# Reordered loads, relaid weights and a shared zero fill in the head of a two-layer adaLN transformer on eight cores

## The chip, the cores and the metric

One Trainium2 chip, eight cores. Every core runs the same program on its own sequence of 256 tokens and its own conditioning vector; the weights are the same for all, and no core speaks to another. The metric is the device time of the slowest core, in microseconds (us).

## What is computed

Two layers, each an attention and a feed-forward part, both with adaptive layer norm. x is [256, 256] on each core. The conditioning vector c (256 numbers) goes through silu and a 256 x 1536 matrix wmod; its six parts of 256 are shift, scale and gate for the attention and shift, scale and gate for the feed-forward part:

```
mod = silu(c) @ wmod                      # shift_a scale_a gate_a shift_b scale_b gate_b
h = layernorm(x) * (1 + scale_a) + shift_a
x = x + gate_a * attention(h)
h = layernorm(x) * (1 + scale_b) + shift_b
x = x + gate_b * feed_forward(h)
```

Layer 0 has 16-head attention with rotary embedding and a mixture of 16 experts of which each token takes six; layer 1 has differential attention and a gated feed-forward part of width 1024. All is float32.

## The kernel before

The program is written engine by engine, with semaphores by hand, and each engine's stream is in the order in which it stands in the code. The change lies in the head, from the first instruction to the projection of q, k and v of layer 0, and in the layout of two weights.

**Loads.** SyncE (SP) issues, in this order: cond (both layers' vectors); the shift part of wmod (columns 0 to 255 of both k halves, 256 KB, two pieces of 1 KB in each of 128 partitions); the scale part, the same; the query and key columns of w_qkv (512 KB, two pieces of 2 KB); the value columns (256 KB, two of 1 KB); the other four parts of wmod (1 MB); wo, the rest of the constants, small vectors, and the first 13 weight tiles of 384 KB (`weights_load`). ScalarE issues x (256 KB, one piece of 2 KB in each partition) and the first constants, with the identity for transposes (80 KB), ahead of its own work.

**VectorE.** It zeroes `warm`, sets `eps`, zeroes the unused half of `k_pad` for even and for odd heads (64 partitions x 2048 each), and then takes the layer norm of x (`norm_vector`: bn_stats L235, bn_aggr L239, xn L244), copies shift and 1 + scale out of PSUM (`modulation_vector`, L162 and L163) and makes the second half of h (`norm_vector_h`, L278).

**ScalarE.** silu of cond (L1676), a table load, logarithm and exponential for the reciprocal deviation (`norm_scalar_rstd`, L253 and L256), then the first half of h (`norm_scalar`, L271), and later the copies of q and k (L444).

**TensorE.** `keep_clock` (L106) multiplies the zero tile `warm` by itself; nobody reads the result. 14 of them open the program, then the shift products (`modulation_tensor`, L152, eight products of 128 x 64), two keep_clock products, the scale products (eight more), four transposes of xn (`norm_tensor`, L264), two keep_clock products, the projection (`qkv_tensor_project`, L307) and the turning of q and k (L433), then the attention, whose first scores are L549.

**GpSimd** zeroes the stacks of q and k and other tiles, splits six weight tiles into two parts each (L753, L759), and gates the output weights of layer 0 (`gate_weights`, L495).

`norm_scalar` and `norm_vector_h` wait for `mod_ready` (shift and scale copied) and `turned` (the transposes done); the projection waits for both halves of h, then for its weights.

Of the kernel before, what the change touches and what calls it, by code (L numbers as in the profile page):

```python
# [29 lines left out]
P = 128  # L30
T, D = 256, 256
BT = T // P
KD = D // P
# [34 lines left out]
MASKED = -1e30  # L68
A_MOD, A_GATE, B_MOD, B_GATE = 0, 2 * D, 3 * D, 5 * D

# [43 lines left out]
def modulation_parts(sb, sem):  # L114
    shared = Parts()
    shared.columns_done, shared.mod_ready, shared.gate_product, shared.gate_parts, shared.gate_sized, shared.gate_ready = (
        sem(f"{n}") for n in ("mod_columns_done", "mod_ready", "gate_product", "gate_parts", "gate_sized",
                              "gate_ready"))
    every = []
    for i in range(4):  # L120
        mo = Parts()
        mo.sems, mo.i, mo.layer, mo.part = shared, i, i // 2, "ab"[i % 2]
        mo.base = (A_MOD, B_MOD)[i % 2]
        mo.gate_base = (A_GATE, B_GATE)[i % 2]
        mo.gate_bank = (7, 6, 3, 3)[i]
        mo.columns_bank, mo.columns_at = ((6, 0), (0, 0), (6, 0), (1, 0))[i]
        mo.columns_in = sem(f"wmod{mo.layer}{mo.part}_in")
        mo.pieces = (1, 1, 2, 4)[i]
        mo.scale_in = sem("wmod0a_scale_in") if i == 0 else None
        mo.shift, mo.scale = (sb(f"{n}{mo.layer}{mo.part}", [P, KD], F32) for n in ("shift", "scale"))  # L130
        mo.gate = sb(f"gate{mo.layer}{mo.part}", [P, D], F32)
        every.append(mo)
    for i in range(4):

        every[i].gate_in, every[i].gate_pieces = every[i | 1].columns_in, every[i | 1].pieces
    return every
# [5 lines left out]
def modulation_tensor(pe, c, mo, first=0, last=2 * KD):  # L142

    pe.wait_ge(mo.columns_in, 16 * mo.pieces)
    if mo.i >= 2:

        pe.wait_ge(mo.sems.gate_sized, mo.i)
    for j in range(first, last):
        if j == KD and mo.scale_in is not None:
            pe.wait_ge(mo.scale_in, 16)  # L150
        for k in range(KD):
            mm = pe.matmul(c.ps[:, mo.columns_bank, mo.columns_at + COLS * j:mo.columns_at + COLS * (j + 1)],  # L152
                           c.wmod[:, k, mo.base + j * P:mo.base + (j + 1) * P],
                           c.cond_silu[:, mo.layer, k:k + 1].to_broadcast([P, COLS]), start=(k == 0), stop=(k == KD - 1))
    if last == 2 * KD:
        mm.then_inc(mo.sems.columns_done, 1)
# [10 lines left out]
def gate_tensor(pe, c, mo, first=0, last=KD):  # L167

    pe.wait_ge(mo.gate_in, 16 * mo.gate_pieces)
    pe.wait_ge(c.cond_wide_ready, 2)  # L170
    for k in range(first, last):
        mm = pe.matmul(c.ps[:, mo.gate_bank, 0:D], c.cond_wide[:, mo.layer, k, :],
                       c.wmod[:, k, mo.gate_base:mo.gate_base + D], start=(k == 0), stop=(k == KD - 1))
    if last == KD:
        mm.then_inc(mo.sems.gate_product, 1)
# [121 lines left out]
def qkv_tensor_project(pe, c, q):  # L297

    wait_h(pe, q.norm)
    pe.wait_ge(q.w_in, 16 * q.w_pieces)  # L300
    for n, (t, bank, at, lo, hi, done) in enumerate(q.products):
        if q.wv_in is not None and n == BT:
            pe.wait_ge(q.wv_in, 16)
        if q.gate is not None and bank == q.gate.gate_bank:
            pe.wait_ge(q.gate.sems.gate_sized, q.gate.i + 1)
        for k in range(KD):
            mm = pe.matmul(c.ps[:, bank, at:at + hi - lo], c.h[:, k, t * P:(t + 1) * P], c.w_qkv[:, k, lo:hi],  # L307
                           start=(k == 0), stop=(k == KD - 1))
        if done is not None:
            mm.then_inc(done, 1)  # L310
# [1157 lines left out]
def program(nc, args):  # L1468
    with ExitStack() as stack:
# [19 lines left out]
        c.cond_wide = sb("cond_wide", [P, 2, KD, P], F32)  # L1489
        c.wmod = sb("wmod", [P, KD, 6 * D], F32)  # L1490
        w_attn = sb("w_attn", [P, KD * QKV + GROUPS * D], F32)
        c.w_qkv = w_attn[:, 0:KD * QKV].rearrange("p (k n) -> p k n", k=KD)
        c.wo = w_attn[:, KD * QKV:].rearrange("p (f n) -> p f n", f=GROUPS)
# [98 lines left out]
        def _(sp):  # L1592
            sp.dma_start(c.cond[:], args.cond).then_inc(cond_in, 16)
            sp.dma_start(c.wmod[:, :, 0:D], args.wmod[0][:, :, 0:D]).then_inc(mo0a.columns_in, 16)
            sp.dma_start(c.wmod[:, :, D:2 * D], args.wmod[0][:, :, D:2 * D]).then_inc(mo0a.scale_in, 16)
            w_qkv0 = args.w_attn[0][:, 0:KD * QKV].rearrange("p (k n) -> p k n", k=KD)
            sp.dma_start(c.w_qkv[:, :, 0:512], w_qkv0[:, :, 0:512]).then_inc(q0.w_in, 16)
            sp.dma_start(c.w_qkv[:, :, 512:QKV], w_qkv0[:, :, 512:QKV]).then_inc(q0.wv_in, 16)
            sp.dma_start(c.wmod[:, :, 2 * D:], args.wmod[0][:, :, 2 * D:]).then_inc(mo0b.columns_in, 16)
            sp.dma_start(c.wo, args.w_attn[0][:, KD * QKV:]).then_inc(o0.wo_in, 16)  # L1600
# [12 lines left out]
            for t in range(EARLY_SPLITS + RAW_SLOTS, W_TILES):  # L1613
# [3 lines left out]
                if t in BESIDE:  # L1617
                    piece = slice(D * BESIDE.index(t), D * BESIDE.index(t) + D)
                    sp.dma_start(c.wmod[:, :, piece], args.wmod[1][:, :, piece])\
                        .then_inc(mo1a.columns_in if t in BESIDE[:2] else mo1b.columns_in, 16)  # L1620
# [9 lines left out]
        def _(pe):  # L1630
            pe.wait_ge(warm_set, 1)
            keep_clock(pe, c, 7, 14)
            pe.wait_ge(cond_silu_done, 1)
            modulation_tensor(pe, c, mo0a, 0, KD)
            keep_clock(pe, c, 7, 2)
            modulation_tensor(pe, c, mo0a, KD, 2 * KD)
            pe.wait_ge(consts_in, 16)
            norm_tensor(pe, c, norm0a)
            keep_clock(pe, c, 7, 2)
            qkv_tensor_project(pe, c, q0)  # L1640
            qkv_tensor_turn(pe, c, q0, 0, 6)
            pe.wait_ge(pads_set, 2)
            pe.wait_ge(fills, FILLS)
# [28 lines left out]
        def _(a):  # L1672
            a.dma_start(c.x[:], args.x).then_inc(x_in, 16)
            a.dma_start(c.consts[:, 0:C_FIRST], args.consts[:, 0:C_FIRST]).then_inc(consts_in, 16)
# [3 lines left out]
            a.wait_ge(eps_set, 1)  # L1678
            norm_scalar_rstd(a, c, norm0a)
            norm_scalar(a, c, norm0a)  # L1680
            for t in range(BT):
# [88 lines left out]
        def _(v):  # L1770
            v.memset(c.warm[:], 0.0).then_inc(warm_set, 1)  # L1771
            v.memset(c.eps[:], EPS).then_inc(eps_set, 1)
            for half in range(2):
                other = slice(64 * (1 - half), 64 * (1 - half) + 64)
                v.memset(c.k_pad[half][other, :, :].bitcast(F32), 0.0).then_inc(pads_set, 1)
            norm_vector(v, c, norm0a, lambda t: v.wait_ge(x_in, 16))
# [169 lines left out]
```

## Time and profile before

| | us |
|---|---|
| median of 3 runs | 184.86 (184.81 to 184.91) |
| the profiled execution | 185.03 |
| its span on the slowest core (7) | 183.2 |
| spans of the eight cores | 182.0 to 183.2 |
| busy on core 7: TensorE products / VectorE / ScalarE / GpSimd | 170.3 / 127.7 / 106.1 / 88.7 |

The profile is one execution; times in it count from the start of the core's span. A chain of waits goes back from the last instruction: at each step to what released it. A row of the timeline has the start, the length, engine, line, operation and tiles, and in brackets how long the engine sat idle before it and what ended that. In a table by stretch the last number is what the core's DMA engines moved in GB/s, and the one ahead of it their mean busy share.

### The profile page before, as it was taken

The page shows a single profiled execution, that of the slowest core. Times are in us where ns is not written, and L with a number is a line of the kernel's source. Part 1 is how long each engine was busy: PE and PEld are TensorE (multiplying, and loading weights), DVE is VectorE, ACT ScalarE, POOL GpSimd, SP SyncE. Part 2 cuts the span into 40 slices and gives each one's busy share as a digit, 9 for nine tenths or more (in the row PEclk, how much of TensorE's full clock was granted, in tenths as well). Part 3 has the DMA queues.
Part 4 walks back from the last instruction along what each step waited for, and adds up shares of the span by engine and source line. Part 5 has one row for each costly group of instructions (what it writes and reads, how often), then busy time and mean ns, then how long its engine had stood idle before and what let it go on. Part 6 is the DMA issues. An engine that isn't in the chain of part 4 may idle for free.

```text
span 183.2 us, 3901 instructions; the slowest of 8 cores (182.0 to 183.2 us)
## 1 busy us (share of the span) xinstructions
PE 170.3 (93%) x1359; PEld 135.1 (74%) x1359; DVE 127.7 (70%) x351; ACT 106.1 (58%) x231; POOL 88.7 (48%) x95
## 2 busy tenths in 40 slices
PE   7798999899899999999999999898999888999991
PEld 2355897546499999999999797564665555789991
DVE  5628796764779999777768888798554676645543
ACT  4316958594367676677775439717568872154340
POOL 8601899550008888888884066654455830000000
PEclk9999999999999999999999999999999999999999
DMA  4899985270002799989740000000000000000001
GB/s 115 210 304 311 314 285 178 88 263 0 0 0 82 177 293 214 316 236 301 192 124 4 0 2 0 0 1 6 1 4 1 4 0 2 4 2 0 4 0 57
DMA packets 9123, 18.74 MB, mean 102 GB/s; under 512 B 1392, under 2 KB 4240, under 8 KB 9104
## 3 DMA queue, kind: packets, MB, share of 16 engines
q1 hardware_dynamic: 8816, 18.15, 33.6%
q10 hardware_dynamic: 288, 0.34, 0.6%
q8 instruction: 11, 0.18, 0.4%
q14 instruction: 8, 0.07, 0.1%
HBM read 18.19 MB, written 0.26 MB: 101 GB/s over the span
## 4 chain that ended last, share of the span: by engine, by line
PE 73%; ACT 8%; DVE 7%; DMA 5%; issue 4%; SPq 1%; POOL 1%; DVEq 0%; ACTq 0%; POOLq 0%
PE ps L819 24%; PE ps L873 12%; PE ps L1183 6%; DMA wmod<-in_wmod 4%; PE ps L106 3%; PE ps L307 3%; PE ps L152 2%; PE ps L595 2%; PE ps L1172 2%; PE ps L608 2%; PE ps L549 2%; PE ps L583 2%; PE ps L1133 2%; PE ps L1216 2%; PE ps L433 2%
## 5 line engine op out<-in xcount | busy, mean ns | idle before, releaser
L759 POOL TENSOR_TENSOR w_lo<-w_raw,w_hi 128x768 fp32r<-128x768 f32 x30 | 55.5, 1852 | 29.1 <-ACT w_hi L751 21.5
L819 PE MATMUL ps<-q_rows,w_hi 128*128 128x256 f32 x240 | 44.5, 284 | 0.0
L819 PEld LDWEIGHTS ps<-q_rows,w_hi 128*128 128x128 f32 x240 | 37.4, 192 | 0.4 <-issue 0.4
L819 PE MATMUL ps<-q_rows,w_lo 128*128 128x256 f32 x120 | 33.7, 283 | 0.0
L873 PE MATMUL ps<-w_hi,q_rows 128*128 128x256 f32 x120 | 25.9, 286 | 0.0
L751 ACT ACTIVATE w_hi<-w_raw 128x768 fp32r<-128x768 f32 x24 | 20.1, 846 | 7.3 <-PE ps L873 7.3
L819 PEld LDWEIGHTS ps<-q_rows,w_lo 128*128 128x128 f32 x120 | 23.0, 192 | 0.0
L873 PEld LDWEIGHTS ps<-w_hi,q_rows 128*128 128x128 f32 x120 | 20.5, 191 | 0.2
L884 ACT ACTIVATE probs<-ps 128x256 f32<-128x256 f32 x30 | 11.5, 384 | 12.3 <-PE ps L819 12.3
L106 PE MATMUL ps<-warm 128*128 128x512 bf16 x53 | 17.1, 422 | 1.3 <-DVE warm L1771 1.3
L1445 POOL TENSOR_SCALAR_AFFINE_SELECT probs<-probs 128x256 f32<-128x256 f32 (+1 forms) x24 | 11.7, 490 | 13.3 <-ACT probs L1286 13.2
L1286 ACT ACTIVATE probs<-ps 128x512 f32<-128x512 f32 x24 | 13.7, 584 | 6.0 <-PE ps L1172 5.3
L903 DVE TENSOR_TENSOR probs<-probs,ps 128x256 f32<-128x256 f32 x30 | 12.4, 414 | 6.3 <-ACT probs L884 6.3
L873 PE MATMUL ps<-w_lo,q_rows 128*128 128x256 f32 x60 | 16.8, 283 | 0.0
L916 DVE TENSOR_TENSOR q_rows<-ps,q_rows 128x256 fp32r<-128x256 f32 x22 | 9.3, 422 | 5.5 <-ACT q_rows L897 5.3
L695 DVE TENSOR_REDUCE maxima<-ps 128x2 f32<-128x512 f32 x16 | 10.5, 688 | 2.3 <-PE ps L549 2.2
L1338 DVE TENSOR_REDUCE unit_maxima<-ps 128x2 f32<-128x512 f32 x16 | 10.4, 684 | 1.9 <-PE ps L1135 1.4
L873 PEld LDWEIGHTS ps<-w_lo,q_rows 128*128 128x128 f32 x60 | 11.5, 192 | 0.0
L307 PE MATMUL ps<-w_attn,h 128*128 128x256 f32 (+2 forms) x48 | 10.9, 383 | 0.3 <-ACT h L271 0.3
L665 ACT ACTIVATE probs<-ps 128x512 f32<-128x512 f32 x16 | 9.0, 594 | 3.3 <-PE ps L583 3.2
L307 PEld LDWEIGHTS ps<-w_attn,h 128*128 128x128 f32 x48 | 7.9, 190 | 3.6 <-issue 1.9
L908 DVE TENSOR_TENSOR ps<-probs,ps 128x256 f32<-128x256 f32 x22 | 9.4, 429 | 0.8
(175 smaller groups left out, 341.7 us busy)
## 6 DMA issues: line engine op xcount, KB each, us to landing
w_raw<-in_w_tiles SPq DMA_DIRECT2D x30, 384.0 KB, 5.0
wmod<-in_wmod SPq DMA_DIRECT2D x8, 256.0 KB, 5.5
w_attn<-in_w_attn SPq DMA_DIRECT2D x3, 512.0 KB, 8.2
wmod<-in_wmod SPq DMA_DIRECT2D x1, 1024.0 KB, 11.3
w_attn<-in_w_attn SPq DMA_DIRECT2D x1, 768.0 KB, 8.0
x_tokens<-in_x ACTq DMA_DIRECT2D x1, 256.0 KB, 3.1
w_attn<-in_w_attn SPq DMA_DIRECT2D x1, 256.0 KB, 8.3
q_rows<-max_rows SPq DMA_DIRECT2D x16, 2.0 KB
```

The costliest lines, as they stand in the source:

```text
L106: pe.matmul(c.ps[:, bank, :], c.warm[:, 0:P], c.warm[:, :], start=True, stop=True)
L307: mm = pe.matmul(c.ps[:, bank, at:at + hi - lo], c.h[:, k, t * P:(t + 1) * P], c.w_qkv[:, k, lo:hi], start=(k == 0), stop=(k == KD - 1))
L695: v.tensor_reduce(c.maxima[h // PER_GROUP][:, :, h:h + 1], ps[:, row0_bank(h), :].rearrange("p (q k) -> p q k", q=BT), AX.X, ALU.max).then ...
L751: eng.activation(w.hi[t % W_SLOTS][:], w.raw[:, t % RAW_SLOTS, :], ACT.Copy).then_inc(w.hi_done, 1)
L759: g.tensor_tensor(w.lo[t % W_SLOTS][:], w.raw[:, t % RAW_SLOTS, :], w.hi[t % W_SLOTS][:].bitcast(F32), ALU.subtract)\
L819: mm = pe.matmul(c.ps[:, up_bank(n), part * T:(part + 1) * T], a[:, at:at + P], b[:, k, :], start=(first and e == 0), stop=(last and e == ...
L873: mm = pe.matmul(c.ps[:, y_bank(t), 0:D], a[:, n % 2, t * P:(t + 1) * P], b[:, 2 * KD * P:], start=(n == m.first and e == 0), stop=(n == m ...
L884: a.activation(c.silu[:, n % 2, :], c.ps[:, up_bank(n), 0:T], ACT.Silu).then_inc(m.sems.silu_done, 1)
L903: v.tensor_tensor(c.act[:, n % 2, :], c.silu[:, n % 2, :], c.ps[:, up_bank(n), T:2 * T], ALU.mult)\
L1183: mm = pe.matmul(ps[VT * j:VT * (j + 1), bank, at + first:at + T], of(kt), probs, start=(kt == 0), stop=(kt == 1), skip_group_check=True)
L1286: a.activation(c.probs[:, m % PROB_SLOTS, :], ps[:, key_bank(m), :], ACT.Exp, scale=SCALE).then_inc(o.exp_done, 1)
L1445: g_.affine_select(out=at, in_=at, compare_op=ALU.is_ge, fill=0.0, base=0, pattern=[[0, count], [1, P]], channel_multiplier=-1).then_inc(o ...
```

## The change

x moves from ScalarE's queue to SP's, behind cond. wmod is laid out by part on the host and in SBUF (`[P, 6, KD, D]` instead of `[P, KD, 6 * D]`), so that a part is one piece of 2 KB in each partition; w_qkv is laid out as a query-and-key block (one piece of 4 KB) and a value block (one of 2 KB). On TensorE the first keep_clock run has 12 products instead of 14, the two between shift and scale products go, the transposes and their wait come ahead of the scale products, and three keep_clock products instead of two stand ahead of the projection. VectorE zeroes only one of the two halves of `k_pad`; ScalarE zeroes the other with four copies of 64 x 512 of `warm`, between the reciprocal deviation and h, and TensorE waits for five fills instead of two ahead of the attention.

```diff
-A_MOD, A_GATE, B_MOD, B_GATE = 0, 2 * D, 3 * D, 5 * D
+A_MOD, A_GATE, B_MOD, B_GATE, PARTS = 0, 2, 3, 5, 6
...
-                           c.wmod[:, k, mo.base + j * P:mo.base + (j + 1) * P],
+                           c.wmod[:, mo.part_of + j // KD, k, (j % KD) * P:(j % KD + 1) * P],
...
-                       c.wmod[:, k, mo.gate_base:mo.gate_base + D], start=(k == 0), stop=(k == KD - 1))
+                       c.wmod[:, mo.gate_part, k, :], start=(k == 0), stop=(k == KD - 1))
...
-            mm = pe.matmul(c.ps[:, bank, at:at + hi - lo], c.h[:, k, t * P:(t + 1) * P], c.w_qkv[:, k, lo:hi],
+            mm = pe.matmul(c.ps[:, bank, at:at + hi - lo], c.h[:, k, t * P:(t + 1) * P],
+                           c.w_qkv[lo // BANK][:, k, lo % BANK:lo % BANK + hi - lo],
                            start=(k == 0), stop=(k == KD - 1))
...
-        c.wmod = sb("wmod", [P, KD, 6 * D], F32)
+        c.wmod = sb("wmod", [P, PARTS, KD, D], F32)
...
-        c.w_qkv = w_attn[:, 0:KD * QKV].rearrange("p (k n) -> p k n", k=KD)
+        c.w_qkv = [w_attn[:, KD * lo:KD * hi].rearrange("p (k n) -> p k n", k=KD) for lo, hi in ((0, BANK), (BANK, QKV))]
...
         def _(sp):
             sp.dma_start(c.cond[:], args.cond).then_inc(cond_in, 16)
-            sp.dma_start(c.wmod[:, :, 0:D], args.wmod[0][:, :, 0:D]).then_inc(mo0a.columns_in, 16)
-            sp.dma_start(c.wmod[:, :, D:2 * D], args.wmod[0][:, :, D:2 * D]).then_inc(mo0a.scale_in, 16)
-            w_qkv0 = args.w_attn[0][:, 0:KD * QKV].rearrange("p (k n) -> p k n", k=KD)
-            sp.dma_start(c.w_qkv[:, :, 0:512], w_qkv0[:, :, 0:512]).then_inc(q0.w_in, 16)
-            sp.dma_start(c.w_qkv[:, :, 512:QKV], w_qkv0[:, :, 512:QKV]).then_inc(q0.wv_in, 16)
-            sp.dma_start(c.wmod[:, :, 2 * D:], args.wmod[0][:, :, 2 * D:]).then_inc(mo0b.columns_in, 16)
+            sp.dma_start(c.x[:], args.x).then_inc(x_in, 16)
+            sp.dma_start(c.wmod[:, 0, :, :], args.wmod[0][:, 0, :, :]).then_inc(mo0a.columns_in, 16)
+            sp.dma_start(c.wmod[:, 1, :, :], args.wmod[0][:, 1, :, :]).then_inc(mo0a.scale_in, 16)
+            sp.dma_start(w_attn[:, 0:KD * BANK], args.w_attn[0][:, 0:KD * BANK]).then_inc(q0.w_in, 16)
+            sp.dma_start(w_attn[:, KD * BANK:KD * QKV], args.w_attn[0][:, KD * BANK:KD * QKV]).then_inc(q0.wv_in, 16)
+            sp.dma_start(c.wmod[:, 2:, :, :], args.wmod[0][:, 2:, :, :]).then_inc(mo0b.columns_in, 16)
...
-                    piece = slice(D * BESIDE.index(t), D * BESIDE.index(t) + D)
-                    sp.dma_start(c.wmod[:, :, piece], args.wmod[1][:, :, piece])\
+                    part = BESIDE.index(t)
+                    sp.dma_start(c.wmod[:, part, :, :], args.wmod[1][:, part, :, :])\
...
             pe.wait_ge(warm_set, 1)
-            keep_clock(pe, c, 7, 14)
+            keep_clock(pe, c, 7, 12)
             pe.wait_ge(cond_silu_done, 1)
             modulation_tensor(pe, c, mo0a, 0, KD)
-            keep_clock(pe, c, 7, 2)
-            modulation_tensor(pe, c, mo0a, KD, 2 * KD)
             pe.wait_ge(consts_in, 16)
             norm_tensor(pe, c, norm0a)
-            keep_clock(pe, c, 7, 2)
+            modulation_tensor(pe, c, mo0a, KD, 2 * KD)
+            keep_clock(pe, c, 7, 3)
             qkv_tensor_project(pe, c, q0)
             qkv_tensor_turn(pe, c, q0, 0, 6)
-            pe.wait_ge(pads_set, 2)
+            pe.wait_ge(pads_set, 5)
...
         def _(a):
-            a.dma_start(c.x[:], args.x).then_inc(x_in, 16)
             a.dma_start(c.consts[:, 0:C_FIRST], args.consts[:, 0:C_FIRST]).then_inc(consts_in, 16)
...
             norm_scalar_rstd(a, c, norm0a)
+            a.wait_ge(warm_set, 1)
+            for piece in range(4):
+                a.activation(c.k_pad[1][0:64, 2 * piece:2 * piece + 2, :],
+                             c.warm[0:64, :].rearrange("p (j n) -> p j n", j=2), ACT.Copy).then_inc(pads_set, 1)
             norm_scalar(a, c, norm0a)
...
-            for half in range(2):
-                other = slice(64 * (1 - half), 64 * (1 - half) + 64)
-                v.memset(c.k_pad[half][other, :, :].bitcast(F32), 0.0).then_inc(pads_set, 1)
+            v.memset(c.k_pad[0][64:P, :, :].bitcast(F32), 0.0).then_inc(pads_set, 1)
...
-        return _np.concatenate([halves(qkv).reshape(128, -1), halves(wo).reshape(128, -1)], axis=1)
+        return _np.concatenate([halves(m).reshape(128, -1) for m in (qkv[:, 0:512], qkv[:, 512:768], wo)], axis=1)
+
+    def by_part(m):
+        return halves(m).reshape(128, 2, 6, 256).transpose(0, 2, 1, 3)
...
-    args.wmod = [give("wmod0", halves(a["L0_wmod"])), give("wmod1", halves(a["L1_wmod"]))]
+    args.wmod = [give("wmod0", by_part(a["L0_wmod"])), give("wmod1", by_part(a["L1_wmod"]))]
```

## Rows read from the trace of the kernel before

**Rows 1.** Span and mean granted TensorE clock of each core.
```profile
core 0: 182.6 us, clock 1.000
...
core 7: 183.2 us, clock 0.998
```

**Rows 2.** Chain of waits of core 7, 0 to 21 us: start, length, what.
```profile
1.99 7.08 DMA wmod<-in_wmod
...
9.20 1.08 PE ps L152 x8
10.28 0.46 PE ps L264 x4
...
10.82 0.58 ACT h L271
...
11.48 3.69 PE ps L307 x8
```

**Rows 3.** Chain of waits of core 0, 0 to 12 us.
```profile
1.26 5.65 DMA wmod<-in_wmod
...
7.04 1.08 PE ps L152 x8
8.11 0.43 PE ps L106 x2
8.54 0.84 PE ps L152 x8
9.38 0.46 PE ps L264 x4
...
9.93 0.57 ACT h L271
```

**Rows 4.** Timeline of GpSimd on core 7, 17 to 62 us.
```profile
38.66 2.81 POOL L495 TENSOR_TENSOR w_attn<-w_attn,gate0a 128x256 f32<-128x256 f32 x4 [3.82 <-DVE gate0a L205]
```

**Rows 5.** Timeline of core 7, 0 to 12 us.
```profile
0.80 0.41 ACTq L1673 DMA_DIRECT2D x_tokens<-in_x  x1
...
1.25 0.70 SPq L1594 DMA_DIRECT2D wmod<-in_wmod  x1
1.26 5.08 PE L106 MATMUL ps<-warm 128*128 128x512 bf16 x14 [1.26 <-DVE warm L1771]
...
3.95 1.76 DVE L1775 MEMSET k_pad<- 64x2048 f32 x1 [0.48 <-issue]
...
5.64 0.68 DVE L235 BATCH_NORM_STATS2 ln_stats<-x_tokens 128x6 f32<-128x256 f32 x2
...
6.89 0.33 ACT L256 ACTIVATE ln_rstd<-ln_log_var 128x1 f32<-128x1 f32 x2
7.11 0.80 DVE L244 TENSOR_SCALAR ln_xn<-x_tokens,ln_moments,ln_rstd 128x256 f32<-128x256 f32 x2 [0.46 <-ACT ln_rstd L256]
...
10.39 0.15 DVE L163 TENSOR_SCALAR scale0a<-ps 128x2 f32<-128x2 f32 x1
```

**Rows 6.** DMA issues of cores 7, 6 and 7: size each, us from issue to landing.
```profile
x_tokens<-in_x ACTq DMA_DIRECT2D x1, 256.0 KB, 3.1
...
wmod<-in_wmod SPq DMA_DIRECT2D x1, 256.0 KB, 5.8
...
w_attn<-in_w_attn SPq DMA_DIRECT2D x1, 512.0 KB, 8.2
```

**Rows 7.** Two stretches on core 7, then two on core 0.
```profile
4.00:9.07 5.07, 3.84 (x18) 1.75 (x16) 3.38 (x7) 1.98 (x5) 3.39 (x10) 1.00 0.81 203
8.00:12.00 4.00, 2.47 (x16) 1.78 (x17) 1.17 (x5) 0.57 (x1) 0.00 (x0) 1.00 0.99 291
...
4.00:7.89 3.89, 3.30 (x16) 1.63 (x15) 3.37 (x7) 1.76 (x5) 3.40 (x10) 1.00 0.77 207
8.00:12.00 4.00, 3.67 (x22) 2.33 (x20) 1.17 (x5) 0.57 (x1) 0.00 (x0) 1.00 0.98 319
```

**Rows 8.** ScalarE's copies: L444 by source on core 7, L751 on the page.
```profile
L444 ACT ACTIVATE k_pad<-ps x6: 592/592/593, 18.9 to 23.2; 64x512 fp32r<-64x512 f32 x6
...
L751 ACT ACTIVATE w_hi<-w_raw 128x768 fp32r<-128x768 f32 x24 | 20.1, 846 | 7.3 <-PE ps L873 7.3
```

More of the change, by code:

```diff
@@ L122, in modulation_parts @@
         mo.sems, mo.i, mo.layer, mo.part = shared, i, i // 2, "ab"[i % 2]
-        mo.base = (A_MOD, B_MOD)[i % 2]
-        mo.gate_base = (A_GATE, B_GATE)[i % 2]
+        mo.part_of = (A_MOD, B_MOD)[i % 2]
+        mo.gate_part = (A_GATE, B_GATE)[i % 2]
         mo.gate_bank = (7, 6, 3, 3)[i]
```

## The prediction

> **What bounds the kernel now.** I read the spans of the cores first, then the chain of waits of the slowest core and of a typical one, then the order of work and the transfers in the first 12 us, where the change lies. The time is that of the slowest core, and the cores don't agree: 183.2 us on core 7, 182.6 on core 0 [rows 1]. The difference arises in the head. On core 7 the chain goes through the scale half of the modulation weights: issued at 1.99, landed 7.08 later at 9.07, then eight products, the transposes, and ScalarE's half of h at 10.82 [rows 2]. On core 0 that half was no limit: the shift half landed at 6.91, and eight products, two keep_clock products, eight products and the transposes ran without a gap until h at 9.93 [rows 3]. From h to the end of the span it is 172.4 us on core 7 (183.2 less 10.82) and 172.7 on core 0. So what follows h is a chain of fixed length, and a microsecond saved ahead of h on the slowest core is a microsecond of the result, as long as nothing else comes late. The one engine that runs off this chain, GpSimd, has room: before it gates the output weights it waits 3.8 us for VectorE [rows 4].
>
> The profiled execution took 185.03 us, 1.83 more than its span and 0.17 more than the median, 184.86. I work against 185.03 and leave the 0.17 as a margin for the six cores that I don't work out. About 0.2% (0.37 us) is what a measurement of this kernel can tell from no change.
>
> **The change, part by part.**
>
> *Issue.* x leaves ScalarE's queue and becomes second on SP's. Its issue took 0.41 us, that of a modulation half 0.70 [rows 5]. With 0.41 for each issue of 128 rows and the gaps of 0.05 as now, x goes out at 1.25, the shift half at 1.7, the scale half at 2.15 (1.99 before), the query and key weights at about 2.6, as before. The constants go out first on ScalarE's queue, 0.4 us earlier; they aren't late now and won't be.
>
> *Landing of x.* Not shown in this place, so bounded. From below: it landed 3.1 us after its issue on the other queue [rows 6], which gives 4.35. From above: the transfer that now holds this place, the shift half, took up to 5.8 us (core 6) [rows 6], which gives 7.05. I take 4.4: x is one piece of 2 KB in each partition, as in its own row, and only the 2 KB of cond lie ahead of it; the half that took 5.8 shared the engines with x.
>
> *Landing of the halves.* What lies ahead of the scale half is the same (cond, x, constants, shift half, itself, some 850 KB); only pieces of 1 KB become pieces of 2 KB. While the 1 KB pieces moved, from 4.00 to the landing of the scale half, core 7 had 203 GB/s and core 0 207; from 8 to 12 us, with larger pieces, 291 and 319 [rows 7]. Lower bound of the gain: none. Upper bound: the early stretch runs at the later rate. I take the upper one: in the early stretch the transfer engines were busy 0.81 and 0.77 of the time, later 0.99 and 0.98 [rows 7], so they weren't full but fed too slowly, which fits a price for each piece. Then on core 7 the scale half lands at 4 + 5.07 x 203/291 = 7.54 instead of 9.07, and on core 0 the shift half lands at 4 + 2.91 x 207/319 = 5.9 instead of 6.91. The Trainium skill, page "DMA: Bandwidth & Descriptors", section "Specifications", puts the smallest transfer for full rate at 512 B; by it pieces of 1 KB lose nothing, the halves would land when they do now, and the sum would be that of the first rival below. The rates of rows 7 speak against it, though the slow stretch is also the first one of eight cores that all start to load.
>
> *VectorE.* One of two zero fills of 1.76 us goes. Now the second starts at 3.95 and holds the statistics until 5.64, though x is there at 3.9 [rows 5, 6]; after, the fill ends at 3.5 and x at 4.4 is what ends last. From the statistics to both halves of xn it is 2.27 us (5.64 to 7.91) [rows 5], so xn is whole at 6.75 instead of 7.91.
>
> *ScalarE.* Four fills of 64 x 512 stand between the reciprocal deviations and h. Nearest row: copies into the same tile and shape, 0.59 us each, 2.4 with their gaps [rows 8]. A fill can hardly cost less than half of that or more than a copy of 128 x 768 from SBUF, 0.85 [rows 8]; I take 0.6 and a start in every 0.61. The deviations are done 1.58 us after the statistics start (5.64 to 7.22) [rows 5], so at 6.0, and the fills at 8.4. They cost nothing as long as h is ready no sooner; if x lands after 4.7, they are what h waits for, and each us of x costs a us.
>
> *TensorE.* Warm-up: 14 products end at 6.34 on core 7; two less, at 0.21 each as the pair on core 0 took 0.43, end at 5.9 [rows 5, 3]. Then the shift products (1.08), the transposes (0.46), the scale products (0.84 to 1.08); the pair of keep_clock products between, 0.43, is gone [rows 3]. On core 0: shift half at 5.9, products from 6.05 to 7.1 (xn has been whole since 6.75, so the transposes don't wait), transposes to 7.6, scale products to 8.45. From the last product to h it was 0.54 on core 7, because the transposes lay between (10.28 to 10.82), while VectorE had shift and scale ready at 10.54 [rows 2, 5]. With the transposes in front only the two small copies remain, 0.26, and 0.05 to start: h at 8.75 instead of 9.93. On core 7: transposes at 7.4, scale half at 7.54, products from 7.68 to 8.76, h at 9.1 instead of 10.82. If xn were late, the scale products would now stand behind the transposes that wait for it. The three keep_clock products after them (0.64) lie beside the copies and h (0.3 + 0.57) and cost nothing.
>
> *What is next.* The projection needs the query and key weights, which landed at 10.82 on core 7 (2.62 + 8.2) [rows 6], 0.66 ahead of its start at 11.48 [rows 2]. With the same 1.53 gained they land at 9.3; the projection could start at 9.1 + 0.66 = 9.75. They stay hidden, but with 0.45 to spare. The wait for five fills instead of two is met ten us later. The parts of layer 1 load 20 us and more ahead of their use: nothing.
>
> *Sum.* The slowest core's h moves from 10.82 to 9.1, 1.7 us: 185.03 - 1.7 = **183.3**.
>
> **The rivals.**
>
> *The layout brings no rate.* The scale half lands at 9.07 plus the 0.16 of its later issue, h at 9.23 + 0.14 + 1.08 + 0.31 = 10.76 on the slowest core, and what the other cores gain isn't seen: 184.9, no change. For it: the early loads meet those of seven other cores, whatever their pieces. Against it: the engines were idle a fifth of that stretch [rows 7]. Chance 0.12.
>
> *The query and key weights become the bound.* The halves come earlier, but these weights, already in 2 KB pieces, land at 10.82 as now, and the projection starts at 10.9 instead of 11.48: 184.45. Chance 0.09.
>
> *x behind cond, and the fills behind x: slower.* Place: ScalarE's queue, deviations, then fills, then h. Price: h = landing of x + 0.05 + 1.58 + 2.4. It is slower than before when x lands after 6.8, 5.5 us after its issue. The shift half in this place took up to 5.8, the scale half behind it 7.08 [rows 2, 6]; at 7.08 x lands at 8.33, h comes at 12.4 and the time is 186.6; halfway between 5.8 and 7.08 it is 185.9. Against it: x took 3.1 with the same number of rows. Chance 0.07.
>
> **How the numbers follow.** The forecast has 0.70; its own range is 182.6 (every core like core 0 after the change, h at 8.75 and the 0.17 of the median gained, with some rate above my bound) to 184.0 (half of the gain in rate, or x at 5.8). The range to 184.6 takes in the second rival and leaves out the first and the third and a little of each end. Chances: faster 0.70 + 0.09 and a little of what is unnamed, 0.80; same, the first rival, 0.12; slower, the third, 0.08.
>
> **What would show it.** Right: statistics start between 4.2 and 4.7; the scale half lands before 7.7 on the slowest core; h on ScalarE between 8.6 and 9.3 on every core; the projection 0.66 behind it; from h to the end still 172.4 to 172.7. Wrong: a rate near 205 GB/s from 4 to 8 us still (layout); the projection waiting for its weights (second rival); h starting right behind the last fill with shift and scale long there (third); or a tail longer than 172.7, which would mean that something behind h was not of fixed length.

## The result and the profile after

The changed kernel takes 186.72 us (median of four runs, 185.96 to 187.13) beside 184.86 for the kernel before (184.81 to 184.91): a ratio of 1.009, 95% interval 1.0059 to 1.0121. It is slower, by some 0.9%; the forecast was 183.3. Where below a run stands far above the rest (204.94, 200.89, 204.15), cores of one die ran at a lower clock throughout; the ratios leave such runs out, and with them two (187.27 and 187.57) that show only the effect told here, so these two ratios are a little too low.

The profiled execution took 187.13 us. First the spans of its cores, with the mean granted TensorE clock; rows 1 have two cores of before.

```profile
core 0: 182.2 us, clock 0.995
core 1: 182.2 us, clock 1.000
core 2: 182.5 us, clock 0.997
core 3: 185.1 us, clock 0.982
core 4: 182.8 us, clock 1.000
core 5: 182.5 us, clock 0.994
core 6: 185.4 us, clock 0.981
core 7: 183.9 us, clock 0.989
```

Five cores stand at 182.2 to 182.8, within the 182.0 to 183.2 of before. Cores 3, 6 and 7 are longer, and they alone have a clock under 0.99. In the other three runs of the changed kernel it is other cores (0 and 1; 1 and 2; 4, 5 and 6), again those with 0.982 to 0.989; no run is without some.

The page of the slowest core, 6, has in its second part the clock in 40 equal slices of 4.6 us; the table by stretch of the same core shows the place (the clock is the third number from the end).

```profile
PEclk9859999999999999999999999999999999999999
```

```profile
6.00:8.00 2.00, 0.37 (x2) 0.40 (x3) 1.13 (x2) 1.96 (x4) 1.49 (x9) 0.90 1.02 317
8.00:10.00 2.00, 2.00 (x11) 2.00 (x11) 0.00 (x0) 0.00 (x0) 0.00 (x0) 0.50 1.04 328
...
12.00:14.00 2.00, 2.00 (x6) 0.70 (x4) 1.17 (x5) 0.56 (x1) 0.00 (x0) 0.50 0.92 304
14.00:16.00 2.00, 2.00 (x6) 0.94 (x5) 0.00 (x0) 0.31 (x1) 0.00 (x0) 0.89 1.00 332
```

From 8 to 14 us the granted clock is 0.50, the lower of the two levels, 1.2 GHz instead of 2.4, through shift products, transposes, scale products and the start of the projection. Nothing later in the page is under 9. What the engine did before, in the timeline of core 6:

```profile
1.26 4.20 PE L106 MATMUL ps<-warm 128*128 128x512 bf16 x12 [1.26 <-DVE warm L1774]
...
7.63 1.94 PE L152 MATMUL ps<-cond_silu,wmod 128*128 128x64 f32 x8 [2.17 <-DMA wmod<-in_wmod]
...
9.36 1.06 PE L264 MATMUL ps<-consts_t,ln_xn 128*128 128x128 f32 x4
...
10.22 1.81 PE L152 MATMUL ps<-cond_silu,wmod 128*128 128x64 f32 x8
...
12.32 0.56 ACT L271 ACTIVATE h<-ps,shift0a,scale0a 128x256 f32<-128x256 f32 x1 [4.36 <-DVE scale0a L163]
...
13.10 1.70 PE L307 MATMUL ps<-w_attn,h 128*128 128x512 f32 x2
```

And of core 0, where the clock held:

```profile
1.26 5.19 PE L106 MATMUL ps<-warm 128*128 128x512 bf16 x12 [1.26 <-DVE warm L1774]
...
5.50 1.62 DVE L244 TENSOR_SCALAR ln_xn<-x_tokens,ln_moments,ln_rstd 128x256 f32<-128x256 f32 x2 [0.46 <-ACT ln_rstd L256]
5.52 2.17 ACT L1681 ACTIVATE k_pad<-warm 64x512 fp32r<-64x512 bf16 x4
...
6.97 1.08 PE L152 MATMUL ps<-cond_silu,wmod 128*128 128x64 f32 x8 [0.52 <-DMA wmod<-in_wmod]
...
7.89 0.61 PE L264 MATMUL ps<-consts_t,ln_xn 128*128 128x128 f32 x4
...
8.33 1.00 PE L152 MATMUL ps<-cond_silu,wmod 128*128 128x64 f32 x8
...
9.63 0.56 ACT L271 ACTIVATE h<-ps,shift0a,scale0a 128x256 f32<-128x256 f32 x1 [1.94 <-DVE scale0a L163]
```

The twelve keep_clock products take 5.19 us on core 0 and 4.20 on core 6: at the lower level one takes 0.43, at the upper 0.21, so the run is the shorter the earlier the clock rises. On core 6 it ended at 5.46, and the shift half of wmod came at 7.50. TensorE sat idle for 2.17 us, and then the clock fell: shift products 1.94 instead of 1.08, transposes 1.06 instead of 0.61, scale products 1.81 instead of 1.00. On cores 3 and 7 the idle gap was 1.90 and 1.52; on the five others 0.18 to 1.16. On core 7 the products right behind the gap still ran at the upper level, and the fall came with the scale products:

```profile
7.78 1.08 PE L152 MATMUL ps<-cond_silu,wmod 128*128 128x64 f32 x8 [1.52 <-DMA wmod<-in_wmod]
...
8.69 0.61 PE L264 MATMUL ps<-consts_t,ln_xn 128*128 128x128 f32 x4
...
9.13 1.72 PE L152 MATMUL ps<-cond_silu,wmod 128*128 128x64 f32 x8
```

What it costs: from the start of the shift products to h it is 4.69 on core 6 and 2.66 on core 0, 2.03 more. From h to the end core 6 needs 173.1 (185.4 less 12.32), the five undisturbed cores 172.4 to 172.9, so some 0.5 more goes in the projection. By these numbers core 6 would have had h at 10.29 at full clock, and a span of 182.8: in this execution the fall costs it 2.6 us. Core 7 would then have been the slowest, with h at 10.44 (7.78 and 2.66) and a span of some 182.9. So by this estimate the rest of the change has gained some 0.3 on the slowest core's 183.2 [rows 1], and the runs below that keep the clock don't show even that.

That this is so little has a reason of its own, the landings. The shift half landed at 6.6 to 7.6 on the eight cores (before: 6.0 to 7.0), the scale half at 7.7 to 8.4 (before: 7.3 to 9.1); their means are 7.15 and 8.03, before 6.62 and 8.00. The half that everything waits for came later, not earlier. The rates, with the transfer share ahead of them, in the tables by stretch of cores 6 and 7:

```profile
core 6: us, PE busy (x) PEld busy (x) DVE busy (x) ACT busy (x) POOL busy (x), PEclk, DMA share, GB/s
4.00:6.00 2.00, 1.46 (x6) 0.39 (x4) 1.24 (x5) 1.10 (x6) 2.00 (x2) 1.00 0.59 111
...
core 7: us, PE busy (x) PEld busy (x) DVE busy (x) ACT busy (x) POOL busy (x), PEclk, DMA share, GB/s
4.00:6.00 2.00, 2.00 (x6) 0.60 (x4) 0.10 (x1) 0.59 (x1) 2.00 (x2) 1.00 0.73 166
6.00:8.00 2.00, 0.47 (x4) 0.25 (x3) 1.48 (x6) 1.16 (x6) 1.39 (x9) 1.00 0.92 307
```

Two stretches, as before: 111 to 201 GB/s from 4 to 6 us on the eight cores (mean 161; before 118 to 182, mean 154), and 257 to 337 from 6 to 8 (mean 307; before 274). Pieces of twice the size have not lifted the slow stretch, and x now stands ahead of the shift half in it.

### The profile page after: what moved, and what is told of

It reads as the page before. It is cut to its first block, busy times and chain, and to the rows that moved or that the text cites. A ratio compares the mean times of both kernels' runs of the same rounds, so it can differ in the third digit from the quotient of the medians.

```text
span 185.4 us, 3893 instructions; the slowest of 8 cores (182.2 to 185.4 us)
## 1 busy us (share of the span) xinstructions
PE 171.9 (93%) x1351; PEld 137.2 (74%) x1356; DVE 126.5 (68%) x350; ACT 108.2 (58%) x235; POOL 88.8 (48%) x95
## 4 chain that ended last, share of the span: by engine, by line
PE 75%; ACT 7%; DVE 7%; DMA 4%; issue 3%; POOL 1%; SPq 1%; DVEq 0%; ACTq 0%; POOLq 0%
PE ps L820 23%; PE ps L874 12%; PE ps L1184 6%; PE ps L152 4%; PE ps L106 4%; DMA wmod<-in_wmod 3%; PE ps L307 3%; PE ps L596 2%; PE ps L1173 2%; PE ps L609 2%; PE ps L550 2%; PE ps L1134 2%; PE ps L584 2%; PE ps L1217 2%; PE ps L264 2%
## 5 line engine op out<-in xcount | busy, mean ns | idle before, releaser
L1287 ACT ACTIVATE probs<-ps 128x512 f32<-128x512 f32 x24 | 13.7, 584 | 6.0 <-PE ps L1173 5.3
L106 PE MATMUL ps<-warm 128*128 128x512 bf16 x45 | 15.0, 434 | 1.4 <-DVE warm L1774 1.3
L152 PE MATMUL ps<-cond_silu,wmod 128*128 128x64 f32 x64 | 9.8, 305 | 2.2 <-DMA wmod<-in_wmod 2.2
L152 PEld LDWEIGHTS ps<-cond_silu,wmod 128*128 128x128 f32 x64 | 9.6, 226 | 2.7 <-issue 2.6
L307 PE MATMUL ps<-w_attn,h 128*128 128x256 f32 (+2 forms) x48 | 11.5, 396 | 0.0
```

Source lines behind the costliest of these rows:

```text
L106: pe.matmul(c.ps[:, bank, :], c.warm[:, 0:P], c.warm[:, :], start=True, stop=True)
L1287: a.activation(c.probs[:, m % PROB_SLOTS, :], ps[:, key_bank(m), :], ACT.Exp, scale=SCALE).then_inc(o.exp_done, 1)
```

## The experiments

They ask two things: is it the fall of the clock that makes the change slower, and what would bring the halves earlier. Medians of the kernel before beside the experiments are 184.93 to 184.95.

**More keep_clock products.** The changed kernel with a longer first run, so that no gap is left:

```diff
-            keep_clock(pe, c, 7, 12)
+            keep_clock(pe, c, 7, 20)
```

> The changed kernel with 20 keep_clock products at the start instead of 12. Theory A (the clock): on cores 3, 6 and 7 TensorE sat idle for 1.90, 2.17 and 1.52 us between the warm-up and the shift products, the granted clock fell after that, and the products and the projection ran at half speed; on the other five cores the idle time was at most 1.16 us and the clock stayed. The eight further products bridge that gap: no core shows a clock below 0.99, h is made between 9.6 and 10.3 on every core, and the time is that of the five undisturbed cores of the changed kernel, 182.0 to 182.8 of span, 184.1 to 184.7. Theory B (the loads and the fills): x behind cond lands up to 5.75 and the shift half up to 7.6, and the fills on ScalarE stand before h; more keep_clock products change nothing in that, and the time stays at 186 to 187.

Measured: 185.21 us (184.76 to 185.69, ten runs), ratio 1.0012 [0.9997, 1.0027]. In all ten runs every core's mean clock is 0.996 or more. The loss of 0.9% is gone, so it was the clock. But the run is now the bound, as the timeline of core 0 shows:

```profile
1.26 7.36 PE L106 MATMUL ps<-warm 128*128 128x512 bf16 x20 [1.26 <-DVE warm L1774]
8.46 1.00 PE L152 MATMUL ps<-cond_silu,wmod 128*128 128x64 f32 x8
```

The shift half was there at 6.8; the products wait for no transfer but for the warm-up, which ends at 8.6 where the clock rises late (7.2 on the core where it rises first). h comes at 9.93 to 11.04.

**As many as before, in the places of before.**

```diff
-            keep_clock(pe, c, 7, 12)
+            keep_clock(pe, c, 7, 14)
             pe.wait_ge(cond_silu_done, 1)
             modulation_tensor(pe, c, mo0a, 0, KD)
+            keep_clock(pe, c, 7, 2)
```

> The changed kernel with the keep_clock products of before at the two places where some were taken away: 14 at the start instead of 12, and 2 behind the shift products. Theory A: the idle time ahead of the shift products is 0.43 us shorter, 1.7 on a core like core 6, so the clock falls on fewer cores than before, though perhaps not on none: 184.3 to 186.5, and in each run the slowest core is one whose mean clock is below 0.99 if the time is above 185. Theory B: 186 to 187, and slow cores with a mean clock of 0.995 and more.

Measured: 185.02 us (184.71 to 185.63, ten), 1.0006 [0.9993, 1.0019]; clock 0.994 or more everywhere, h at 9.81 to 10.75. With the clock kept, everything else in the change together comes to nothing that can be told from no change. Which of the two places keeps it this run doesn't say; in the run with 20 none stand between the halves, and the clock is kept too.

**The TensorE stream alone.** The kernel before, with its loads, layout and fills, and only this edit:

```diff
-            keep_clock(pe, c, 7, 14)
+            keep_clock(pe, c, 7, 12)
             pe.wait_ge(cond_silu_done, 1)
             modulation_tensor(pe, c, mo0a, 0, KD)
-            keep_clock(pe, c, 7, 2)
-            modulation_tensor(pe, c, mo0a, KD, 2 * KD)
             pe.wait_ge(consts_in, 16)
             norm_tensor(pe, c, norm0a)
-            keep_clock(pe, c, 7, 2)
+            modulation_tensor(pe, c, mo0a, KD, 2 * KD)
+            keep_clock(pe, c, 7, 3)
```

> The kernel before with the changed TensorE stream alone: 12, 0 and 3 keep_clock products and the transposes ahead of the scale products; all loads, layouts and fills as before. Theory A: the shift half lands at 5.95 to 7.05 here, up to 0.5 us sooner than in the changed kernel, and the warm-up ends at 5.4 to 6.4, so the gap is 1.0 to 1.6 us where the clock rises early: the clock falls on some core in some runs, 184.5 to 186.5. Theory B: the TensorE stream is harmless, h comes 0.2 to 0.6 us sooner, 184.2 to 184.7, and no core below 0.99.

Measured: 184.96 us (184.18 to 187.27, ten), 0.9996 [0.9977, 1.0015]. In three of the ten runs a clock fell: 187.27 (cores 0 and 6, 0.982), 185.55 (core 2, 0.986), 185.50 (core 7, 0.989); the other seven lie at 184.18 to 185.09. So the stream alone brings the fall, though seldom: with x on ScalarE's queue and the old layout the shift half landed at 5.9 to 7.3, and in the profiled run no gap was over 1.43.

**x back on ScalarE's queue,** all else as changed:

```diff
-            sp.dma_start(c.x[:], args.x).then_inc(x_in, 16)
...
+            a.dma_start(c.x[:], args.x).then_inc(x_in, 16)
             a.dma_start(c.consts[:, 0:C_FIRST], args.consts[:, 0:C_FIRST]).then_inc(consts_in, 16)
```

> The changed kernel with x back on ScalarE's queue, ahead of the constants. x lands at 3.6 to 4.5 on all cores (it did so before) instead of 3.9 to 5.75. Theory A: the shift half still lands after 6.2 and the warm-up still ends at 5.4 where the clock rises early, so the clock still falls on some cores: 185.5 to 187. Theory B: what x and the fills delayed comes back: 184.0 to 184.8, and all cores with a clock of 0.99 or more.

Measured: median 187.25 us (184.69 to 204.94, ten), 1.0068 [1.0031, 1.0106]; a clock fell in eight of the ten, in the run of 184.69 none did. The queue of x isn't what brings the fall. The profiled run shows why it stays: neighbouring cores part the early stretch very unevenly. Its table by stretch:

```profile
core 6: us, PE busy (x) PEld busy (x) DVE busy (x) ACT busy (x) POOL busy (x), PEclk, DMA share, GB/s
4.00:6.00 2.00, 1.83 (x6) 0.50 (x4) 1.46 (x5) 1.99 (x7) 2.00 (x2) 1.00 0.66 113
...
core 7: us, PE busy (x) PEld busy (x) DVE busy (x) ACT busy (x) POOL busy (x), PEclk, DMA share, GB/s
4.00:6.00 2.00, 2.00 (x6) 0.61 (x4) 1.48 (x5) 1.95 (x7) 2.00 (x2) 1.00 0.82 229
```

All even cores had 110 to 160 GB/s there, and their shift half at 7.4 to 7.8; all odd ones 204 to 257, and theirs at 5.6 to 6.0. The odd cores' h at 8.77 to 9.22 (spans 181.1 to 181.6) is what I had forecast for all eight; the even cores' gaps were 1.23 (clock kept), 1.53, 2.02 and 2.08 (fallen).

**The layout alone.** The changed kernel with TensorE's stream, x and the fills as before, so that the new layout of the weights is all that is left of the change:

```diff
-            sp.dma_start(c.x[:], args.x).then_inc(x_in, 16)
...
-            keep_clock(pe, c, 7, 12)
+            keep_clock(pe, c, 7, 14)
...
-            for piece in range(4):
...
+            for half in range(2):
```

> The kernel before with the changed layout of wmod and w_qkv alone (pieces of 2 and 4 KB); queues, TensorE stream and fills as before. Theory C (start-up): from 4 to 6 us the cores get 110 to 260 GB/s in every version run so far, with pieces of 1 KB as of 2 KB, and two neighbouring cores together some 340 to 380; the pieces have no part in it, what one core of a pair gains the other loses, and the slowest core's shift and scale halves land at 6.9 to 7.8 and 7.9 to 9.0 as before: 184.6 to 185.3. Theory D (pieces, as predicted): the halves land 1 us earlier on every core and the time is 183.3 to 184.2.

Measured: 184.86 us (184.44 to 185.47, ten), 0.9989 [0.9971, 1.0007]. Pieces of 2 KB in place of 1 KB gave a mean of 170 GB/s from 4 to 6 us, beside 154 before, and the latest core still had its shift half at 7.7. The layout by itself is worth nothing that can be told from no change.

**The query and key weights first.** The kernel with 14 and 2 keep_clock products, and the load with pieces of 4 KB moved ahead of the two halves:

```diff
             sp.dma_start(c.x[:], args.x).then_inc(x_in, 16)
+            sp.dma_start(w_attn[:, 0:KD * BANK], args.w_attn[0][:, 0:KD * BANK]).then_inc(q0.w_in, 16)
             sp.dma_start(c.wmod[:, 0, :, :], args.wmod[0][:, 0, :, :]).then_inc(mo0a.columns_in, 16)
             sp.dma_start(c.wmod[:, 1, :, :], args.wmod[0][:, 1, :, :]).then_inc(mo0a.scale_in, 16)
-            sp.dma_start(w_attn[:, 0:KD * BANK], args.w_attn[0][:, 0:KD * BANK]).then_inc(q0.w_in, 16)
```

> The changed kernel with 14 and 2 keep_clock products and the query and key weights (512 KB in pieces of 4 KB) loaded ahead of the two modulation halves; a look at the rates, the time itself has to be longer by some 1.5 us. Theory C: from 4 to 6 us the rate is again 110 to 240 GB/s though other bytes in larger pieces now move there, and it is 300 and more after 6 us, though wmod moves there. Theory E: from 4 to 6 us 280 and more, and the slow stretch comes later, with wmod.

Measured: 204.15 us, no time to compare, so only the early rates are read: 176 to 239 GB/s from 4 to 6 us (mean 207, beside 163 with the halves first). From 6 to 8 us, where wmod now moves, it is 212 to 280 (mean 249), less than the means of 274 to 317 of the other kernels in that stretch, and on two cores no more than from 4 to 6. Neither expectation came as a whole: it suggests that part of the slow stretch goes with wmod, whatever its place, and doesn't show it. The shift half came at 8.2 to 9.7, and the clock fell on most cores. One didn't; its timeline (core 2):

```profile
1.26 4.89 PE L106 MATMUL ps<-warm 128*128 128x512 bf16 x14 [1.26 <-DVE warm L1775]
8.58 1.08 PE L152 MATMUL ps<-cond_silu,wmod 128*128 128x64 f32 x8 [2.43 <-DMA wmod<-in_wmod]
```

A gap of 2.43 us, and the products behind it run at full clock; on core 3 a gap of 2.44 ended in the fall. So the length of the gap alone doesn't decide.

**x on ScalarE's queue, with the clock kept.** The last two edits joined: 14 and 2 keep_clock products, and x as before.

```diff
-            sp.dma_start(c.x[:], args.x).then_inc(x_in, 16)
...
-            keep_clock(pe, c, 7, 12)
+            keep_clock(pe, c, 7, 14)
...
+            a.dma_start(c.x[:], args.x).then_inc(x_in, 16)
```

> The changed kernel with x back on ScalarE's queue ahead of the constants, and 14 and 2 keep_clock products. The clock stays (no core below 0.99), and x lands at 3.5 to 4.5 everywhere. Theory C: in each pair of neighbouring cores the shift half lands near 6 on one and near 7.7 on the other; the second kind sets the time, h at 10.2 to 10.6, 184.4 to 185.0, though half of the cores end near 181.5. Theory D: without x ahead on the queue the halves land by 6 and 7 on every core: 183.0 to 184.0.

Measured: 185.07 us (184.87 to 185.38, ten), 1.0005 [0.9989, 1.0021]. Clock 0.994 or more. The shift half came at 5.5 to 7.7, h at 9.07 to 10.87: again early on some cores and late on others, and the latest sets the time. Core 1 stands here almost as core 7 did in the changed kernel, and keeps the clock:

```profile
1.26 4.98 PE L106 MATMUL ps<-warm 128*128 128x512 bf16 x14 [1.26 <-DVE warm L1775]
...
7.79 1.08 PE L152 MATMUL ps<-cond_silu,wmod 128*128 128x64 f32 x8 [1.54 <-DMA wmod<-in_wmod]
...
9.57 1.00 PE L152 MATMUL ps<-cond_silu,wmod 128*128 128x64 f32 x8
```

**Each part of wmod as one block of memory.** In all kernels so far the rows of a part lie 12 KB apart. Here, on the kernel with 14 and 2 keep_clock products, each part of 256 KB is contiguous; the pieces are 2 KB as in the changed kernel. Only the loads of the two halves are shown; those of the other parts follow the same layout.

```diff
-            sp.dma_start(c.wmod[:, 0, :, :], args.wmod[0][:, 0, :, :]).then_inc(mo0a.columns_in, 16)
-            sp.dma_start(c.wmod[:, 1, :, :], args.wmod[0][:, 1, :, :]).then_inc(mo0a.scale_in, 16)
+            sp.dma_start(c.wmod[:, 0, :, :], args.wmod[0][0]).then_inc(mo0a.columns_in, 16)
+            sp.dma_start(c.wmod[:, 1, :, :], args.wmod[0][1]).then_inc(mo0a.scale_in, 16)
...
-        return halves(m).reshape(128, 2, 6, 256).transpose(0, 2, 1, 3)
+        return halves(m).reshape(128, 2, 6, 256).transpose(2, 0, 1, 3)
```

> The changed kernel with 14 and 2 keep_clock products (as e2_keep14) and each part of wmod in one contiguous block of memory, so that the rows of a part follow each other instead of standing 12 KB apart. Theory E (distance of the rows): the slow stretch from 4 to 6 us is the reading of wmod with rows 12 KB apart; it goes, 280 GB/s and more on every core, the shift half lands by 6.0, and the time is 183.0 to 184.2. Theory C: no change against e2_keep14, 120 to 240 GB/s from 4 to 6 us, 184.7 to 185.3.

Measured: 184.50 us (184.18 to 184.86, ten), 0.9969 [0.9954, 0.9984]. The rates from 4 to 6 us are 183 to 247 GB/s on all eight cores (mean 211, beside 163 without this edit), the shift half lands at 6.1 to 6.8, h at 9.41 to 10.15. Faster than the kernel before, and the cores are closer together; but the early stretch still doesn't reach the later rate (mean 306 from 6 to 8 us), and neither expectation came as it stands.

**The same blocks under the order of before:** the layout-alone kernel with this edit and the loads of wmod that go with it, and neither x, TensorE's stream nor the fills changed.

```diff
-        return halves(m).reshape(128, 2, 6, 256).transpose(0, 2, 1, 3)
+        return halves(m).reshape(128, 2, 6, 256).transpose(2, 0, 1, 3)
```

> The layout of e7_layout (queues, TensorE stream and fills as in the kernel before), with each part of wmod in one contiguous block. Theory F (even sharing): in e5_contig both cores of a pair had their shift half at 6.1 to 6.8, where rows 12 KB apart gave 5.7 to 6.0 on one and 7.0 to 7.7 on the other; the same happens here, the slowest h comes at 9.9 to 10.1 instead of 10.7, and the time is 184.2 to 184.5. Theory G: e5_contig gained by the other parts of the change (transposes in front, fills), and contiguous parts alone give nothing: 184.7 to 185.1.

Measured: 184.44 us (183.96 to 184.69, eleven), 0.9970 [0.9958, 0.9982]. The gain over the kernel before is there without anything else of the change but the layout, which alone gave 0.9989. The shift half lands at 4.4 to 6.7, and on the cores where the clock rises late it is now the 14 keep_clock products, ending at 7.1 to 7.3, that set h (9.7 to 10.0).

**The blocks under the change's own TensorE stream,** with 12, none and 3 keep_clock products:

```diff
-            keep_clock(pe, c, 7, 14)
+            keep_clock(pe, c, 7, 12)
...
-            keep_clock(pe, c, 7, 2)
```

> The changed kernel as it is (12, 0 and 3 keep_clock products), with each part of wmod in one contiguous block. Theory A (the gap): the shift half comes up to 1 us sooner on the late cores (6.1 to 6.8 instead of 6.6 to 7.6), so the gap after a warm-up that ends at 5.4 is 0.8 to 1.5 us, where the clock fell at 1.5 and more and held up to 1.2: most runs keep it on all cores, 183.8 to 184.4, a few lose it on one core, 186. Rival: not the gap but the lower number of keep_clock products as such makes the clock fall; then it falls on two or three cores in every run, 186 to 187.

Measured: 184.15 us (183.99 to 184.37, six), 0.9954 [0.9937, 0.9971]. No clock fell in any run (0.994 or more). The largest gap of the profiled run, on core 3:

```profile
7.31 1.08 PE L152 MATMUL ps<-cond_silu,wmod 128*128 128x64 f32 x8 [1.39 <-DMA wmod<-in_wmod]
8.22 0.61 PE L264 MATMUL ps<-consts_t,ln_xn 128*128 128x128 f32 x4
```

Full clock behind it. So twelve products and none between the halves are not too few in themselves; they are too few for a shift half at 7.5. Here h comes at 9.40 to 9.97 on all cores.

**The blocks with 14, none and 3,** the products as a margin against the gap:

```diff
-            keep_clock(pe, c, 7, 12)
+            keep_clock(pe, c, 7, 14)
```

> e5_contig without the two keep_clock products between the shift products and the transposes (14, 0, 3). They stand on the path from the shift half to h, 0.43 us, on every core whose xn is whole by then: h 0.2 to 0.4 sooner, 184.1 to 184.3; on cores where x lands after 5.4 the transposes wait for xn until 8.0 and only part of it comes back. No core below 0.99. If the two products held the clock, some core falls and the time is 185.5 to 187.

Measured: 184.15 us (183.95 to 184.28, five), 0.9953 [0.9936, 0.9970]; no fall, h at 9.16 to 10.07. The two versions can't be told apart; both are faster than the kernel before and than the changed one.

**The same with x on ScalarE's queue:**

```diff
-            sp.dma_start(c.x[:], args.x).then_inc(x_in, 16)
...
+            a.dma_start(c.x[:], args.x).then_inc(x_in, 16)
```

> c1_contig14 with x on ScalarE's queue ahead of the constants, as in the kernel before. x lands at 3.5 to 4.5 on all cores, xn is whole at 7.1 everywhere, the transposes follow the shift products without a wait, and h comes at 9.0 to 9.7: 183.5 to 184.0. If x on its own queue takes from the shift half what it gains (as e8_x_act_keep14 against e2_keep14, 185.07 to 185.02), it is the same as c1_contig14.

Measured: 184.31 us (184.10 to 200.89, eight), 0.9965 [0.9951, 0.9979]. The shift half comes at 4.4 to 6.7, mean 5.77 instead of 6.56, but the slowest core's warm-up ends at 7.4 and its h is at 9.83. What is left there is the length of the warm-up on the cores whose clock rises late.

## Why the prediction was wrong, by its steps

**The keep_clock products: the step that failed.** The forecast took the warm-up's end earlier, 5.9 instead of 6.34, as a gain or nothing, dropped the two products between the halves, and had no rival in which the clock fell. It didn't ask what these products hide: nobody reads them, but they are what TensorE does until the transfer lands. Measured, the fall of the clock behind their removal cost 2.0 us ahead of h and 0.5 behind it on the slowest core; enough products bring 186.72 back to 185.02 or 185.21. Of the 3.2 us by which h came too late there (12.32, forecast 9.1) these are 2.0; the other 1.2 go with the later landings below. Their removal should have been bounded by a loss: a half may land as late as 9.07 [rows 2], and a warm-up that ends earlier leaves TensorE idle until then. The 6.34 was the end on one core: in the same trace the 14 products end at 5.8 on core 1, and TensorE waits there for the shift half already.

```profile
6.74 1.08 PE L152 MATMUL ps<-cond_silu,wmod 128*128 128x64 f32 x8 [0.94 <-DMA wmod<-in_wmod]
```

The Trainium skill, page "TensorE: Matmul & The Clock Gate", section "HAM oscillation — how this bites in real kernels", describes products that wait for a transfer and start again at the lower clock; the trace agrees on cores 3 and 6, behind gaps of 1.90 and 2.17 us, while on core 7, behind 1.52, the fall came later. Whether a gap brings it is not settled by its length: in the profiled executions all gaps up to 1.43 kept the clock; of four from 1.52 to 1.65 two fell and two kept it (these two had 14 products ahead of them, but so had gaps of 1.77 and 2.44 that ended in the fall); one of 2.43 kept it. That the gap brings the fall is shown from two sides: by filling it (20 products, or 14 and 2), and by an earlier landing under the same 12. What decides in the single case stays open.

**Landing of the halves: the second step that failed.** I took the upper bound, the later rate from 4 us on, and so had the shift half at 5.9 and the scale half at 7.54. Measured at 6.6 to 7.6 and 7.7 to 8.4. In no kernel, with pieces of 1, 2 or 4 KB or with contiguous blocks, does the mean rate from 4 to 6 us (154 to 216) reach that from 6 to 8 of the same kernel (249 to 317). In every kernel here the slow stretch stands at the start, which the prediction named as a doubt and then set aside; what moves in it changes its depth: 163 with the rows of wmod 12 KB apart, 207 with the query and key weights first, 211 with blocks. Why the start is slow stays open. On the slowest core the rate from 4 to 8 us was 214, near the 205 that the prediction had named as the sign of its first rival. By the Trainium skill, page "DMA: Bandwidth & Descriptors", section "Specifications", pieces of 1 KB lose nothing, and the sum was to be that of the first rival; the layout-alone run agrees with that, 0.9989 [0.9971, 1.0007]. With the clock kept, that rival's 184.9 is near what came, 185.02, but not by its path: its slowest h waits for a scale half at 9.2, and here core 6 waited for a shift half at 7.5, with h at 10.75. Not counted at all was that x, ahead of the shift half on one queue, is paid for by it: with x back on ScalarE's queue the mean landing goes from 7.15 to 6.78, from 6.91 to 6.28 and from 6.56 to 5.77 in the three pairs of kernels that differ in nothing else (one profiled execution each).

**Landing of x.** It came at 3.8 to 4.1 on the even cores, below the lower bound of 4.35, and at 5.4 to 5.8 on the odd ones, well inside the upper one of 7.05; the value, 4.4, fits neither group. On the odd cores the fills ended at 9.2 to 9.6 and h came 0.46 us or more behind them, so the third rival's mechanism was near and decided nowhere.

**xn** was to be whole at 6.75; it was at 7.12 to 8.17, on the odd cores because x came late, on the even ones for the reason at the end (VectorE beside GpSimd). It was never what h waited for.

**The query and key weights** were the bound on one core, 4: landed at 10.7, the projection waits 0.51 for them. The second rival was real there, and not on the core that sets the time.

**Right:** issues of x and the weights of 0.41 to 0.46 (one of 0.61, on core 7); from the last scale product to h 0.29 to 0.30 (forecast 0.31); the projection 0.64 to 0.65 behind h on four of the five undisturbed cores (forecast 0.66); from h to the end 172.4 to 172.7 on these four, as forecast (172.9 on core 4, where the projection waits, and up to 173.3 where the clock fell); the fills hidden, 2.17 us for four (forecast 2.4). The method, to follow h on the slowest core, held; a slower h was the one direction that I had bounded by a late x alone.

## What to carry to other kernels

Filler products that look idle are a cover: before shortening them, compare their earliest end over all cores and runs with the latest landing of the transfer behind them, and price the clock's fall (here 2.6 us) against the few tenths they cost. A run of a fixed number ends early where the clock rises early, so the same count is too short on one core and the bound on another; bringing the transfer in early and evenly is what allows fewer. And before a larger piece size is credited with a rate, look whether the slow stretch is simply the first one of eight cores that all start to load.

## What the runs showed of the hardware beyond that

**Distance in memory.** The same 2 KB pieces, with a part of the weights contiguous instead of 12 KB from row to row, brought 0.2 to 0.3% in two pairs of kernels that differ in nothing else (185.02 to 184.50, 184.86 to 184.44; in the second pair the intervals of the ratios to the kernel before overlap), and an earlier shift half (mean 6.91 to 6.38, and 6.46 to 5.85). Why stays open: over 4 to 8 us the mean rate of the eight cores rose in the first pair (233 to 259 GB/s) but hardly in the second (233 to 236), and from 4 to 6 us the five kernels with blocks had 168 to 216 in their single profiled executions, so the rate is not the whole of it.

**Neighbours.** When x was on ScalarE's queue under the change, one core of each pair (0 and 1, 2 and 3, ...) had 110 to 160 GB/s from 4 to 6 us and the other 204 to 257; in other kernels other cores are early. It was not explained.

**VectorE beside GpSimd.** On core 0 the two xn instructions ran from 5.50 to 7.12, 0.93 and 0.77 us, beside GpSimd's zero fills of 0.1 to 0.95 us; on core 7 of the kernel before they ran from 7.11 on and took 0.48 and 0.40, 0.80 together [rows 5], with the last of GpSimd's fills beside the first until 7.45. ScalarE's fills are not the cause: on cores 3 and 7 of the changed kernel xn ran beside them from 7.38 and 7.44 on, when GpSimd was done or nearly so, and took 0.40 to 0.41 each. The Trainium skill, page "SBUF — State Buffer", section "Who interferes with whom", says that operations of this kind can use a port pair shared with GpSimd, which one of the two holds for a whole instruction. The trace agrees in that both instructions together take 1.35 to 1.93 us on the even cores, beside GpSimd's fills, and 0.73 on cores 3 and 7, where these are over; no run took the fills away.
